# Loading a graph's adjacency matrix with sixteen converting Pool-queue transfers instead of a staged int32 load and a VectorE cast

### Which function is being tuned?

```python
# x: (2048, 128) float32, adj: (2048, 2048) int32, 0 or 1
x = x + L0_gnn(layernorm(x), adj, W, a)
x = x + L0_ffn(...)      # 8 experts, top 2
x = x + L1_gnn(layernorm(x), adj, ...)   # attention again
x = x + L1_ffn(...)      # state space block
x = x + L2_gnn(layernorm(x), adj, ...)   # adj @ x / degree
x = x + L2_ffn(...)      # 8 experts, top 2
x = x + L3_gnn(layernorm(x), adj, ...)   # attention, two signs
x = x + L3_ffn(...)      # slices and a two-way scan

# the attention of L0_gnn, in words of the reference:
#   h = x @ W;  e = leaky_relu(h @ a1 + (h @ a2).T, 0.2)
#   att = softmax(where(adj > 0, e, -9e15), axis=1);  out = elu(att @ h)
```

### What was edited?

The staging buffers, the 16 casts and SyncE's adjacency loads are gone. GpSimd issues 16 transfers at the start of its program, each from an int32 tile in HBM to a bf16 tile on chip, on its own queue, with one semaphore for each of three groups (tiles 0 to 3, 4 to 9, 10 to 15). VectorE's loop of the first stage becomes three loops, each behind the wait for the whole of its group.

```diff
+ADJ_GROUPS = ((0, 4), (4, 10), (10, 16))
...
-        adj_in = big[:, 6 * N:8 * N].bitcast(I32).rearrange("p (s n) -> p s n", s=2)
...
                 def masked(jj, b):
 
                     j = jj * 2 + b
-                    if L == "L0":
-                        dve.wait_ge(S(f"adj_landed{b}"), jj * 16 + 16)
-                        dve.tensor_copy(adjT[:, bass.ds(j, 1), :], adj_in[:, b, :]).then_inc(S("adjT"), 1)
                     dve.wait_ge(S("T"), j + (NT * TNUM[v] + 1))
                     dve.wait_ge(S("weights_used"), j + (NT * v + 1))
-                    if L == "L0":
-                        dve.wait_ge(S("adjT"), j + 1)
...
-                with dve.Fori(1 if L == "L3" else 0, NT // 2) as jj:
-                    for b in range(2):
-                        masked(jj, b)
+                if L == "L0":
+                    for q, (j0, j1) in enumerate(ADJ_GROUPS):
+                        dve.wait_ge(S(f"adj_landed{q}"), 16 * (j1 - j0))
+                        with dve.Fori(j0 // 2, j1 // 2) as jj:
+                            for b in range(2):
+                                masked(jj, b)
+                else:
+                    with dve.Fori(1 if L == "L3" else 0, NT // 2) as jj:
+                        for b in range(2):
+                            masked(jj, b)
...
         def _(pool):
             for name, n in CREDITS.items():
                 pool.sem_inc(S(name), n)
+            for q, (j0, j1) in enumerate(ADJ_GROUPS):
+                for j in range(j0, j1):
+                    pool.dma_start(adjT[:, j, :], t["adjT"].rearrange("(j p) n -> j p n", p=P)[j])\
+                        .then_inc(S(f"adj_landed{q}"), 16)
...
-            adj_rows = t["adjT"].rearrange("(j p) n -> j p n", p=P)
-            for b in range(2):
-                sp.dma_start(adj_in[:, b, :], adj_rows[b]).then_inc(S(f"adj_landed{b}"), 16)
...
-            with sp.Fori(1, NT // 2) as jj:
-                for b in range(2):
-
-                    sp.wait_ge(S("adjT"), jj * 2 + (b - 1))
-                    sp.dma_start(adj_in[:, b, :], adj_rows[bass.ds(jj * 2 + b, 1)].rearrange("j p n -> p (j n)"))\
-                        .then_inc(S(f"adj_landed{b}"), 16)
```

### What did one profiled run look like?

The page is one execution under the profiler, slowest core; times in us unless marked ns, Lnnn a source line. Parts: engine busy times, 40 slices in busy tenths (PEclk is TensorE's granted clock), DMA queues, the critical chain, the costliest instruction groups (busy, mean ns, idle before and its releaser), DMA issues.

```text
span 1110.7 us, 15723 instructions
## 1 busy us (share of the span) xinstructions
PE 915.0 (82%) x4930; PEld 711.2 (64%) x4930; DVE 825.6 (74%) x1479; ACT 501.6 (45%) x798; POOL 188.8 (17%) x169
## 2 busy tenths in 40 slices
PE   5795999978956988785979999999769989666568
PEld 3795777747953544443547777777449989633347
DVE  4897898956668766857366999999675789888541
ACT  1553688825526344421004888888426400243220
POOL 0001023100002644421020111130001000036500
PEclk9898899988978778866987999999889999779767
DMA  4583132100000000001001111210000000220001
GB/s 135 189 292 100 62 124 94 48 1 0 0 1 0 1 0 0 0 1 38 1 0 42 58 57 64 106 57 12 1 1 0 0 1 0 66 83 0 1 1 38
DMA packets 23059, 46.49 MB, mean 42 GB/s; under 512 B 5264, under 2 KB 17056, under 8 KB 18912
## 3 DMA queue, kind: packets, MB, share of 16 engines
q1 hardware_dynamic: 23024, 46.06, 12.1%
HBM read 44.87 MB, written 1.18 MB: 41 GB/s over the span
## 4 chain that ended last, share of the span: by engine, by line
PE 64%; DVE 22%; issue 7%; ACT 4%; DMA 1%; POOL 1%; DVEq 0%; ACTq 0%; SPq 0%; POOLq 0%
PE ps L370 21%; PE ps L624 15%; PE ps L1297 4%; DVE h_parts L791 3%; PE ps L291 3%; DVE big L801 2%; PE ps L325 2%; DVE stats L265 2%; PE ps L1497 1%; DVE big L1177 1%; PE ps L985 1%; PE ps L916 1%; PE ps L329 1%; PE ps L1289 1%; PE ps L980 1%
## 5 line engine op out<-in xcount | busy, mean ns | idle before, releaser
L370 PE MATMUL ps<-G,big 128*128 x2048 | 235.0, 279 | 4.2 <-DVE big L491 3.4
L370 PEld LDWEIGHTS ps<-G,big 128*128 128x128 f32 x2048 | 234.3, 195 | 6.1 <-issue 6.1
L624 PE MATMUL ps<-hT_parts,w_parts 128*128 128x512 f32 x576 | 166.8, 401 | 4.3 <-POOL w_parts L823 3.3
L624 PE MATMUL ps<-h_parts,w_parts 128*128 128x512 f32 x576 | 164.0, 395 | 6.3 <-DVE h_parts L791 6.0
L801 DVE TENSOR_TENSOR big<-big 128x512 f32<-128x512 f32 x192 | 140.7, 736 | 11.9 <-ACT big L712 9.5
L791 DVE TENSOR_TENSOR h_parts<-big,h_parts 128x512 fp32r<-128x512 f32 x192 | 147.2, 767 | 1.2
L491 DVE SCALAR_TENSOR_TENSOR big<-big,adjT 128x2048 f32<-128x2048 f32 x48 | 109.9, 2292 | 46.2 <-PE ps L370 38.7
L712 ACT ACTIVATE big<-ps,b_T 128x512 f32<-128x512 f32 x192 | 131.1, 686 | 18.8 <-PE ps L624 15.8
L705 ACT CAST h_parts<-big 128x512 fp32r<-128x512 f32 x192 | 118.4, 616 | 34.6 <-DVE big L801 33.9
L624 PEld LDWEIGHTS ps<-hT_parts,w_parts 128*128 128x128 f32 x576 | 110.8, 194 | 31.8 <-ACT big L712 4.4
L624 PEld LDWEIGHTS ps<-h_parts,w_parts 128*128 128x128 f32 x576 | 107.2, 188 | 35.9 <-DVE h_parts L791 12.0
(11 more groups left out here) (306 smaller groups left out, 1298.1 us busy)
## 6 DMA issues: line engine op xcount, KB each, us to landing
big<-in_adjT SPq DMA_DIRECT2D x16, 1024.0 KB, 4.8
big<-comb_L SPq DMA_DIRECT2D x14, 1024.0 KB, 4.8
expert_in<-in_L_ffn_W SPq DMA_DIRECT2D x16, 256.0 KB, 5.1
adjT<-in_L_hyinT SPq DMA_DIRECT2D x1, 2336.0 KB, 10.1
expert_in<-in_L_ffn_W SPq DMA_DIRECT2D x16, 128.0 KB, 4.4
adjT<-in_L_hyoutT SPq DMA_DIRECT2D x1, 1024.0 KB, 5.0
out<-x SPq DMA_DIRECT2D x4, 256.0 KB, 2.3
expert_in<-in_L_wx SPq DMA_DIRECT2D x1, 256.0 KB, 3.3
```

Source lines behind the costliest of these rows:

```text
L370: mm = pe.matmul(ps[:, i // TPB, (i % TPB) * VC:(i % TPB + 1) * VC], PR[:, b, i * P:(i + 1) * P], G[:, sign, bass.ds(jj * 2 + b, 1), :], s ...
L624: mm = pe.matmul(out, w[p], xs[q], start=flags["first"] and step == 0, stop=flags["first"] and step == 2, skip_group_check=not flags["first"])
```

### What were the times without the change?

| | us |
|---|---|
| median of 3 runs (1113.12 to 1124.46) | 1115.27 |
| span of the profiled execution | 1110.7 |
| TensorE busy | 915.0 (82%) |
| VectorE busy | 825.6 (74%) |
| ScalarE busy | 501.6 (45%) |
| GpSimd busy | 188.8 (17%) |
| first adjacency transfer issued (after the attention weights) | 7.95 |
| the attention weights landed, TensorE's first product | 9.68 |
| DMA, whole run | 46.49 MB, 42 GB/s mean |

### What happened to the run time?

The kernel now needs 1.7% more time.

| | before | after |
|---|---|---|
| median, us | 1119.26 (1113.12 to 1124.46, 4 runs) | 1133.16 (1132.68 to 1135.66, 4 runs) |
| profiled span, us | 1110.7 | 1131.1 |
| first attention product on the adjacency starts, us | 37.50 | 54.37 |
| VectorE busy, us | 825.6 | 807.7 |
| bytes moved, MB | 46.49 | 38.10 |

The kernel became slower: the ratio to before is 1.017, interval 1.0136 to 1.0203. (The two medians of the table alone would give 1.012: of the four times of the kernel before, two lie at 1113 to 1115 us and two at 1123 to 1124. Its median over 19 later runs on one chip is 1113.55 us, and 1133.16 is 19.6 us above that.) VectorE's busy time fell by 17.9 us and the transfers by 8.4 MB, and neither shows in the time.

What follows compares the result with a forecast made beforehand. The prediction took TensorE to set the pace in the first attention pass. From 1115.3 us it took off 2 us of gain and added 4 us for later loads: 1117 us, range 1109 to 1137.

Steps and rivals of the forecast that it cites:

- casts run beside matmuls, so taking them off brings little: First attention pass: TensorE's matmuls take 60.1 us, VectorE's masking and casts 56.2 us, so removing 16 casts does not bring 19.5 us.
- 1 to 3 us of gain from the first cast and the idle time: Start of the first attention pass: first cast 1.14 us ahead of masking, at most 1.8 us TensorE idle; counted as 2 us.
- the 1.8 us: First attention pass: time TensorE sat idle between its matmuls, taken as the most that could be gained there.
- if the queues share evenly, x and the attention weights come 3 to 5 us later: Loads at kernel start: 16 MB from a second queue start beside x and delay everything behind; estimated at 4 us.
- the prediction's rival, that the second queue comes too late to touch x: Loads at kernel start: the second queue's first descriptors come too late, only the gain is left, 1112 us; no separate chance given.
- x served one 512-byte piece per 8 KB row: Load of x at kernel start: a risk of 10 to 30 us more, outside the sum; no separate chance given.
- a converting transfer that moves only 200 GB/s: Adjacency loads for the first attention pass: a risk of 10 to 30 us more, outside the sum; no separate chance given.

### Why was the prediction wrong?

What was measured: 1133.16 us against 1119.26 us, ratio 1.017 (1.0136 to 1.0203), and 19.6 us more than the 1113.55 us of 19 later runs of the kernel before. Forecast were 1117 us (1109 to 1137), and most likely a change within 1%.

**Main cause.** The sixteen early transfers on the Pool queue hold back the small attention weights on SyncE's queue, on which the first stage depends. The weights landed at 27.3 us instead of 9.7, and all that follows started 16.9 us later, of 20.4 us by which the profiled span grew. With the same transfers issued only after the weights had landed, the weights came at 9.74 us and the kernel took 1112.9 us, ratio to before 0.9987 (0.9967 to 1.0006).

All kernels (weights: the start of TensorE's first product, us; loop: the start of the first product on the adjacency; both from one profiled execution each):

| | weights | loop | time |
|---|---|---|---|
| before | 9.68 | 37.50 | 1113.55 and 1113.98 (19 runs each) |
| converting, after the weights | 9.74 | 37.76 | 1112.9 |
| converting, all early, 64 transfers, rows of 2 KB | 14.76 | 41.51 | 1116.96 |
| converting, all early, 16 transfers, rows of 2 KB | 15.77 | 42.55 | 1119.18 |
| converting, four tiles early, the rest after the weights | 19.12 | 46.62 | 1122.24 (one run) |
| converting, all early, 64 transfers, rows of 8 KB | 19.77 | 46.26 | 1120.85 |
| converting, all early, 16 transfers, rows of 8 KB (the change) | 27.29 | 54.37 | 1133.16 |
| before, plus eight plain tiles early, rows of 8 KB | 27.36 | 54.23 | 1132.2 (one run) |

**The step "casts run beside matmuls, so taking them off brings little" held.** TensorE's loop took 60.15 us before and 60.21 after, while VectorE's idle time before the masking rose from 4.2 to 22.6 us.

**The step "1 to 3 us of gain from the first cast and the idle time" failed: the term of 2 us measured 0.14.** The first cast stood on the chain, but beside it ran ScalarE's first weight tile, which ended only 0.2 us before the cast did. Without the cast VectorE waits for that tile instead. The idle time was no second item, as nearly all of it is TensorE's wait for this same first tile. Timeline of the kernel before, 7 to 60 us:

```profile
32.76 3.90 ACT L389 ACTIVATE big<-big,K 128x2048 f32<-128x2048 f32 x2 [0.28 <-ACT big L386]
33.70 1.22 DVE L486 CAST adjT<-big 128x2048 int32 x1
...
37.50 22.73 PE L370 MATMUL ps<-G,big 128*128 x177 [1.75 <-DVE big L491]
```

The prediction read the 1.8 us as idle time between products; 1.75 of it lies before the first one, and after the change it is 1.62. From ScalarE's step ahead of the weight tiles (L386) to the loop it was 6.09 us before (31.41 to 37.50) and 5.95 after (48.42 to 54.37). It was 6.09 too in the kernel that kept its casts beside eight added plain loads, and 5.94 to 5.96 in each of the five other kernels without casts. The times alone could not tell 2 us of gain from none: with the transfers behind the weights the interval of the ratio is 0.9967 to 1.0006.

**The step "if the queues share evenly, x and the attention weights come 3 to 5 us later" failed, and it is what the result hangs on.** It had the right sign and the wrong size, a term of 4 us that measured 16.9. Of the two loads that it named, only one was late. x came at 7.16 us (7.26 before), as GpSimd's first transfer was issued only at 4.46 us and its queue moved its first packets between 6 and 7 us. So the prediction's rival, that the second queue comes too late to touch x, was right about x, and its conclusion, that only the gain is left, was wrong: the weights took the full loss. The 3 to 5 us stood for an even split of the bytes. The runs show turns by rows and not by bytes: from 15 to 25 us the Pool queue moved 527 packets (most of them single rows of 8 KB) and SyncE's queue 528 (short ones, 0.23 MB in all), with 96% of the transfer engines' time going to the first. With the same bytes and transfer engines as full, sixteen transfers with rows of 2 KB in place of 8 KB delayed the weights by 6.1 us instead of 17.6. A short row that waits for a long one each time loses many times its own length. The clearest measure is the last 24 rows of the weights on each engine: they took 7.9 us beside rows of 8 KB, 7.8 with transfers a quarter the size and the same rows, and 3.7 and 2.9 us beside rows of 2 KB; alone they took 1.0 us. This very mechanism stood in the prediction as a risk, for x ("x served one 512-byte piece per 8 KB row", 10 to 30 us more), but it was left out of the sum and given too little weight.

An estimate shows that the size fits. Issued behind the weights, the sixteen converting transfers read 16.8 MB between 10.0 and 58.8 us (the last was issued at 18.0 us and landed 40.8 us later), about 345 GB/s. For each of 16 engines that is 8 KB in 0.38 us. 7.9 us for 24 short rows are 0.33 us for each, so about one long row for each short one. The size of the transfers has an effect of its own, on when the jam begins: cutting them to a quarter by partitions, rows of 8 KB unchanged, cut the delay from 17.6 to 10.1 us, while with rows of 2 KB a quarter of the size changed it only from 6.1 to 5.1 us. What makes it is open.

**The other risk, a converting transfer that moves only 200 GB/s, did not come.** By the estimate above it read about 345 GB/s, and no wait for a transfer shows in VectorE's loop. Conversion is cleared a second way: eight plain transfers, added early to the kernel before, brought the weights at 27.36 us and the time to 1132.2 us.

**What stays open.** Of the 20.4 us in the profiled spans 16.9 are there when the loop starts. The other 3.5 us come later, 1.1 us up to the second attention pass (it starts at 276.66 against 258.73 us, 17.9 later) and nearly all the rest up to the third (852.45 against 832.17). The second pass itself took 60.01 us against 58.81, but it took 60.08 in the kernel with the transfers behind the weights, which isn't slower. In the second block another wait for expert weights is on the chain (4.49 and 6.14 us, against one of 4.50). Such waits also stand twice in that kernel (4.79 and 4.18 us). No experiment was made on this remainder.

### What carries over to other kernels?

A transfer issued early isn't free because its data is needed late: ask which small loads are under way or still queued, and let the first wait of the bulk traffic be for them. Beside loads with rows of 512 bytes, 8 KB rows on another queue cost far more here than an even share of the bytes would (17.6 us). If the early start is wanted, shorter rows soften it (6.1 us with rows of 2 KB). Work taken off an engine beside a full TensorE brought nothing here, and even where such work stands on the chain, look at what ran beside it: the wait that is second to last takes its place. Before two idle times are added to a gain, look whether they are the same wait seen from two engines.

### What did the runs show of the hardware that was not expected?

- With both queues full the transfer engines moved as many packets for the one as for the other, whatever their length: 527 and 528 from 15 to 25 us in the kernel after (rows of 8 KB beside short ones), 433 and 431 from 12 to 15 us with 1 MB transfers and rows of 2 KB.
- A load's delay by a second queue depended on the length of the other queue's rows, at the same bytes: 17.6 us with 8 KB and 6.1 us with 2 KB in transfers of 1 MB, 10.1 and 5.1 us in transfers of 256 KB.
- Converting and plain transfers held the weights back alike (27.29 and 27.36 us). The window counts what is written, so that a converting stream shows 215 GB/s where a plain one showed 417 GB/s, with the transfer engines equally full (1.08 and 1.03).
- SyncE's own issues slowed down beside the long rows of the other queue. In the kernel after, seven small loads from 13.9 us on took it 1.25 to 2.4 us each. Full transfer engines alone did not do that: before, the small loads from 11.6 us on took 0.3 to 0.5 us each, with the engines' share at 0.94 to 1.03, and beside 1 MB transfers with rows of 2 KB seven of them from 12.3 us on took 0.3 to 1.3 us, at 1.0 and more. These lines are from the timeline of the kernel after:

```profile
16.04 2.31 SPq L1829 DMA_DIRECT2D gate_b<-in_L_ffn_bg  x1
18.40 2.33 SPq L1830 DMA_DIRECT2D b_T<-in_L_ffn_b  x1
```
